# Attention sums divided in the turned layout, with the reciprocals of the denominators spread by transfers, and the third stage's front placed earlier

## The chip, the cores and the metric

The kernel runs on all 8 cores of one Trainium2 chip. The cores do not talk to each other; each takes 2 of the 16 batches with its own copy of the weights. A time is the device time in microseconds of the slowest core. The time before is the median of 3 runs, 562.36 us.

## The reference

A macaron block on x of shape (16, 1024, 256), float32. `_ffn_ref` is a mixture of 8 experts: softmax over 8 logits, the best 2 experts, their outputs added with gates. Layer norm has no scale.

```python
x = x + 0.5 * _L0_ffn_ref(_layernorm(x, axis=-1), Wg, We, be)
x = x + _L0_attn_ref(_layernorm(x, axis=-1), Wq, bq, Wk, bk, Wv, bv, Wo, bo, token_positions)
x = x + 0.5 * _L0_ffn_ref(_layernorm(x, axis=-1), Wg, We, be)
...
scores = jnp.where(causal, scores, NEG_INF)         # 16 heads of 16 columns, after rope
weights = jax.nn.softmax(scores, axis=-1)
attn = jnp.einsum('bhqk,bhkd->bhqd', weights, V)
concat = attn.transpose(0, 2, 1, 3).reshape(B, S, D)
return concat @ Wo.T + bo
```

## The kernel before

Every engine's program is written out in order by hand; semaphores tie them together. A core's 2048 tokens are 4 **units** of 512 (4 tiles of 128); units 0 and 1 are batch 0, units 2 and 3 batch 1. Products are done in two parts (a high part in a reduced format and the rest), three matmuls for one.

**First stage** (phase a): expert layer, layer norm, projections to q, k, v, rope; q and k go through DRAM.

**Second stage** (phase b): 8 **groups** of 4 heads, 4 groups a batch. For a group TensorE makes scores twice: query-major, of which VectorE takes row maxima (`dve_max`, items in `ps_lower`), and key-major (`pe_score`, in three banks of `ps_upper`), which ScalarE turns into exponentials `W` (L1287); GpSimd masks the diagonal ones; `pe_weigh` multiplies `W` with the values into a fourth bank, 17 rows a head: 16 sums and the denominator. ScalarE copies them to `O` (L1261) and SyncE stores them to the DRAM scratch `o_sums`. The maxima go back as rows of the operand `Qop` through transfers (L1101). The maxima of group g+1 are made in group g, all but the last 4. The order of a group is a string (`FIRST`, `STEADY`, `LAST`) of places: s one score block, w one weigh row, m a maximum, t a turn of maxima, o a copy of sums. The last group has 67 places, 0 to 66; scores 27 to 65 are its second half of queries. At places 21 to 28 ten matmuls that serve nothing (`SPARE`, L1316) fill the wait for the maxima rows.

**Third stage** (phase c), on swapped PSUM halves (experts in `ps_upper`, all else in `ps_lower`): per unit a front of two parts. Part n: `sp_load_unit` loads the sums `OT` and x1; `turn_sums` turns them on TensorE, three transposes a tile (L1442), `attend` on VectorE takes reciprocals (L1514) and multiplies (L1516), `turn_attn` turns the result back with 8 transposes (L483, `attn`), `a_hi` on ScalarE (L1481) and `a_lo` on VectorE (L1524) split it into parts `aT`, `proj` multiplies with Wo (24 matmuls, L495), `x2` adds x1 and takes the moments, `rs` on GpSimd (L457) and `norm` on ScalarE (L464) give the normed unit `xnc`. Part v: `turn` of `xnc` (8 transposes, L483), `hi`, `lo`, `router` (6 matmuls), `logits_out`, `logits`, `top`, `gap` (the gates), `gates`, `gates_out`, `bias`, `acc` (the accumulator set, L617). Then come the experts: per tile 4 blocks of 6 matmuls of 512 columns (`pe_experts`, two blocks a call), combined by VectorE (`dve_combine`) and summed by GpSimd.

Where the front stands is set by two tables. `N_STAGES` and `V_STAGES` give each piece an offset, `N_START` and `V_START` the place in the last group at which part n of units 0 and 1 and part v of unit 0 begin; pieces at places beyond 66 run behind the group (`front_rest`), in order of place. The experts of unit 0's first tile are the pieces `first0` and `first1`. The fronts of units 1 (v), 2 and 3 are written between the experts in the loop over u in `program`: part v of unit u+1 and part n of unit u+2. An expert block of a tile waits for the combine of the tile before it.

## Time and profile before

| | |
|---|---|
| three runs | 561.15, 562.36, 588.02 us, median 562.36 |
| the profiled execution | 559.05 us; slowest core (5) 557.3 us from first to last instruction |
| cores | 553.0 to 557.3 us, mean granted TensorE clock 0.949 to 0.966 |
| busy, share of the span | PE 92%, VectorE 79%, ScalarE 46%, GpSimd 34% |
| chain that ended last | PE 66%, DVE 17%, POOL 4%, ACT 3%, issue 3%, DMA 3% |

The span starts with the first instruction of the core, so 1.75 us of the 559.05 lie around it. On the time axis of core 5 the last group begins at about 393 us and ends with its last weigh rows at 429.7; the loop over the experts runs from there to 547, and 10 us of last combine, sum, store and end follow. PE is TensorE, DVE VectorE, ACT ScalarE, POOL GpSimd, SPq the DMA queue of SyncE. PEclk is the granted clock as a share of 2.4 GHz. A matmul's length in a row contains a modelled end that overlaps the next; the distance between starts is what it costs.

### The profile page before, as it was taken

How to read it: one execution, taken by the hardware profiler on the slowest of the kernel's cores; microseconds unless marked ns; L12 is line 12 of the kernel's file. 1: busy time of each engine (PE TensorE's matmuls, PEld its weight loads, DVE VectorE, ACT ScalarE, POOL GpSimd, SP SyncE). 2: the span in 40 equal slices, each digit the busy share in tenths (PEclk: the TensorE clock that was granted, in tenths of full speed). 3: DMA queues.
4: the chain of work that ended last, by engine and by line, in shares of the span. 5: the costliest groups of instructions: out<-in, count | busy, mean ns of one | idle time of the engine just before them, and what ended most of it. 6: DMA issues, size and time to landing. Idle time of an engine off the chain costs nothing.

```text
span 557.3 us, 8585 instructions; the slowest of 8 cores (553.0 to 557.3 us)
## 1 busy us (share of the span) xinstructions
PE 513.5 (92%) x2890; PEld 338.1 (61%) x2890; DVE 439.2 (79%) x1245; ACT 257.1 (46%) x593; POOL 189.8 (34%) x244
## 2 busy tenths in 40 slices
PE   1789999999967889999999999999999899999997
PEld 1567888888845444544444444445344678788885
DVE  4598998787867987998999989898423788787865
ACT  3531452422324147786878787878575231213000
POOL 7112455181785444342424213131134021302111
PEclk9999999999958588998999999999998999999999
DMA  7810206058766668260917171014000220201010
GB/s 169 236 39 16 61 20 208 1 153 138 219 172 94 197 88 116 37 100 23 186 33 109 32 106 21 4 23 150 17 14 6 55 79 5 73 0 39 1 48 28
DMA packets 28844, 43.41 MB, mean 78 GB/s; under 512 B 4280, under 2 KB 20512, under 8 KB 28032
## 3 DMA queue, kind: packets, MB, share of 16 engines
q1 hardware_dynamic: 28416, 42.76, 34.9%
q8 instruction: 23, 0.38, 0.3%
q14 instruction: 21, 0.17, 0.1%
q0 software_dynamic: 384, 0.10, 0.1%
HBM read 25.58 MB, written 16.91 MB: 76 GB/s over the span
## 4 chain that ended last, share of the span: by engine, by line
PE 66%; DVE 17%; POOL 4%; ACT 3%; issue 3%; DMA 3%; SPq 1%; POOLq 0%; DVEq 0%; ACTq 0%
PE ps_upper L495 20%; PE ps_lower L495 15%; DVE ps_lower L1223 9%; PE ps_upper L1362 9%; PE ps_upper L1346 9%; PE ps_lower L1332 7%; DMA rawE<-in_L_ffn_We_dram 2%; POOL Qop L1146 2%; ACT W L1287 2%; PE ps_lower L483 1%; PE ps_lower L1442 1%; PE ps_upper L483 1%; POOL V L1169 1%; DVE mx L1223 1%; DVE rot L896 1%
## 5 line engine op out<-in xcount | busy, mean ns | idle before, releaser
L1223 DVE CUSTOM_DVE_ANT_0 ps_lower<-ps_lower,mask 128x128 f32<-128x128 f32 (+7 forms) x256 | 186.9, 788 | 29.3 <-PE ps_lower L1332 28.1
L1287 ACT ACTIVATE W<-ps_upper 128x512 f32<-128x512 f32 (+3 forms) x384 | 160.6, 500 | 55.6 <-PE ps_upper L1346 54.5
L1332 PE MATMUL ps_lower<-Kop,Qop 64*128 64x512 f32 (+2 forms) x384 | 112.5, 409 | 12.0 <-DVE mx L1223 9.9
L1346 PE MATMUL ps_upper<-Qop,Kop 64*128 64x512 f32 (+2 forms) x384 | 115.3, 424 | 1.8 <-DMA Qop<-mT 1.0
L1206 POOL TENSOR_SCALAR_AFFINE_SELECT W<-W 128x512 f32<-128x512 f32 x64 | 40.6, 635 | 163.4 <-ACT W L1287 163.4
L495 PE MATMUL ps_lower<-We,xTa 128*128 128x512 f32 x384 | 94.4, 400 | 0.4 <-DVE We L428 0.4
L1346 PEld LDWEIGHTS ps_upper<-Qop,Kop 64*128 64x128 f32 x384 | 58.9, 188 | 57.5 <-ACT W L1287 47.7
L495 PE MATMUL ps_upper<-We,xTc 128*128 128x512 f32 x384 | 92.8, 398 | 0.0
L1362 PE MATMUL ps_upper<-W,V 128*32 128x512 f32 (+3 forms) x768 | 82.4, 519 | 1.3 <-ACT O L1261 0.4
L1332 PEld LDWEIGHTS ps_lower<-Kop,Qop 64*128 64x128 f32 x384 | 61.7, 197 | 34.2 <-DVE mx L1223 26.8
L495 PEld LDWEIGHTS ps_lower<-We,xTa 128*128 128x128 f32 x384 | 71.9, 190 | 17.5 <-DVE We L428 1.1
L495 PEld LDWEIGHTS ps_upper<-We,xTc 128*128 128x128 f32 x384 | 71.4, 188 | 16.7
L631 DVE SCALAR_TENSOR_TENSOR accc<-ps_upper,gates,accc 128x256 f32<-128x256 f32 x64 | 30.8, 480 | 19.3 <-PE ps_upper L495 19.0
L631 DVE SCALAR_TENSOR_TENSOR acca<-ps_lower,gates,acca 128x256 f32<-128x256 f32 x64 | 30.7, 479 | 11.2 <-PE ps_lower L495 11.1
L1362 PEld LDWEIGHTS ps_upper<-W,V 128*32 128x32 f32 x768 | 18.2, 111 | 32.2 <-issue 23.0
L1223 DVE DVE_READ_ACCUMULATOR2_ANT mx<- 128x1 f32 x256 | 36.2, 141 | 0.0
L645 POOL TENSOR_TENSOR accc<-accc,oddc 128x256 f32<-128x256 f32 x16 | 11.8, 738 | 67.6 <-DVE oddc L638 67.6
L457 POOL TENSOR_TENSOR rs<-ve,nhalf 128x4 f32<-128x4 f32 x12 | 12.3, 1022 | 51.8 <-DVE nmean L451 51.8
L645 POOL TENSOR_TENSOR acca<-acca,odda 128x256 f32<-128x256 f32 x16 | 11.7, 739 | 41.6 <-DVE odda L638 41.6
L638 DVE SCALAR_TENSOR_TENSOR oddc<-ps_upper,gates,oddc 128x256 f32<-128x256 f32 x48 | 22.8, 475 | 0.0
L638 DVE SCALAR_TENSOR_TENSOR odda<-ps_lower,gates,odda 128x256 f32<-128x256 f32 x48 | 22.8, 475 | 0.0
L823 ACT ACTIVATE raw<-ps_upper,bqk 128x512 f32<-128x512 f32 x16 | 11.0, 687 | 18.6 <-PE ps_upper L495 18.6
(142 smaller groups left out, 572.8 us busy)
## 6 DMA issues: line engine op xcount, KB each, us to landing
q_split<-part SPq DMA_DIRECT2D x16, 256.0 KB, 3.0
k_split<-part SPq DMA_DIRECT2D x16, 256.0 KB, 3.3
Qop<-q_split SPq DMA_DIRECT2D x16, 256.0 KB, 6.4
Kop<-k_split SPq DMA_DIRECT2D x16, 256.0 KB, 7.4
rawE<-in_L_ffn_We_dram SPq DMA_DIRECT2D x8, 256.0 KB, 9.2
x<-acca SPq DMA_DIRECT2D x4, 512.0 KB, 3.0
v<-V SPq DMA_DIRECT2D x4, 512.0 KB, 4.6
Qop<-q_split SPq DMA_DIRECT2D x16, 128.0 KB, 7.0
```

Of the source, the lines that this page charges most:

```text
L457: own.done(pool.tensor_tensor(ln.rs[:], ln.ve[:], self.mem.nhalf[:], ALU.pow))
L483: ins = pe.transpose(s.psW[:, bank, (k * 2 + i) * P:(k * 2 + i + 1) * P], src[:, 2 * pair + i, k * P:(k + 1) * P], self.mem.ident[:])
L495: ins = pe.matmul(out, stationary(a, k), moving(b, k), start=(n == 0), stop=(n == total - 1))
L631: own.done(dve.scalar_tensor_tensor(out=acc, in0=s.psE[:, c, 0:D], scalar=gates[:, i, 2 * c:2 * c + 1], in1=acc, op0=ALU.mult, op1=ALU.add))
L638: ins = dve.scalar_tensor_tensor(out=odd, in0=s.psE[:, c, D:2 * D], scalar=gate, in1=odd, op0=ALU.mult, op1=ALU.add)
L645: pool.tensor_tensor(acc, acc, s.odd[u % 2][:, i, :], ALU.add).then_inc(s.summed, 1)
L1206: pool.affine_select(out=W, in_=W, compare_op=ALU.is_ge, fill=0.0, base=0, pattern=[[0, HG], [1, P]], channel_multiplier=-1).then_inc(s.ke ...
L1223: dve.tensor_tensor_reduce(tile, tile, m.mask[:, S - w:S], 1.0, LOWEST, ALU.add, ALU.max, m.mx[:, column:column + 1]).then_inc(s.maxed, 1)
L1287: act.activation(m.W[r % SLOTS][:, HEADS[h], c0:512], self.small_bank("score", row * HG + h)[:, c0:512], ACT.Exp, scale=float(DK) ** -0.5) ...
L1332: ins = pe.matmul(s.psM[:, to:to + cols], m.Q[n][half_of(h), item // HALF, h % PAIRS, qt % 4 * P:(qt % 4 + 1) * P], m.K[n][half_of(h), h % ...
L1346: pe.matmul(self.small_bank("score", row)[:, c:512], K[half_of(head), head % PAIRS, kt * P:(kt + 1) * P], Q[half_of(head), j, head % PAIRS ...
L1362: ins = pe.matmul(s.psO[32 * h:32 * h + 32, c0:512], m.V1[g % 2][:, kt, h, :], m.W[r % SLOTS][:, h, c0:512], start=(kt == KEY_TILES[j][0]) ...
```

## The change

The sums stay in the layout in which they were made, heads by rows and tokens along the row, which is also the layout that the projection wants. Both turns are gone. The denominators are stored apart (`o_dens`); once a batch's four groups are stored they are loaded as a 128x128 tile `den_flat`, inverted in one instruction, stored (`o_reciprocals`), and loaded for each unit by 8 transfers that repeat each row on 16 partitions (`den_rows`). `attend` is two multiplications of 128x512 in SBUF, for all 4 tiles; `a_hi` and `a_lo` read `OT` in SBUF. The tables of places are new, and in the loop `proj` and `x2` stand one expert call later.

```diff
-N_START, V_START = (23, 75), (83,)
+N_STAGES = {"attend": 0, "bias": 8, "a_hi": 10, "a_lo": 13, "proj": 17, "x2": 23, "rs": 34, "norm": 38}
+V_STAGES = {"turn": 0, "hi": 3, "lo": 4, "router": 5, "logits_out": 7, "logits": 8, "top": 8, "gap": 11, "gates": 14,
+            "gates_out": 14, "first0": 15, "bias": 16, "acc": 16, "first1": 17}
+N_START, V_START = (9, 50), (55,)
...
+    def sp_load_dens(self, sp, b):
+        for n in range(2):
+            sp.wait_ge(self.b.o_stored[n], self.O_STORES * GROUPS // 2 * (b + 1))
+        sp.dma_start(self.mem.den_flat[:], self.od[b].rearrange("g h n -> (g h n)").rearrange(
+            "(p n) -> p n", p=P)).then_inc(self.c.den_loaded, 16)
+    def sp_store_reciprocals(self, sp, b):
+        sp.wait_ge(self.c.den_ready, b + 1)
+        sp.dma_start(self.rd[b].rearrange("h n -> (h n)").rearrange("(p n) -> p n", p=P),
+                     self.mem.den_flat[:]).then_inc(self.c.den_stored, 16)
+    def dve_reciprocals(self, dve, b):
+        m, s = self.mem, self.c
+        dve.wait_ge(s.den_loaded, 16 * b + 16)
+        dve.reciprocal(m.den_flat[:], m.den_flat[:]).then_inc(s.den_ready, 1)
...
-        sp.dma_start(m.OT[v % 2][:, 0:self.whole, :], src[0:self.whole * P].rearrange(
-            "(c p) n -> p c n", p=P)).then_inc(s.o_loaded[v % 2], 16)
...
+        sp.dma_start(m.OT[v % 2][:], sums[:, cols].rearrange("(c p) n -> p c n", p=P)).then_inc(s.o_loaded[v % 2], 16)
+        for h in range(H // KC):
+            sp.dma_start(m.den_rows[v % 2][h * DK:(h + 1) * DK], dens[h::H // KC, cols].partition_broadcast(
+                DK)).then_inc(s.o_loaded[v % 2], 16)
...
+        def attend(n):
+            dve.wait_ge(s.o_loaded[n % 2], self.O_LOADS * (n // 2 + 1))
+            sums, dens = m.OT[n % 2], m.den_rows[n % 2]
+            for k in range(KC):
+                dve.tensor_tensor(sums[:, k, :], sums[:, k, :], dens[:, k, :], ALU.mult).then_inc(s.attn_ready, 1)
...
@@ SyncE
             for g in range(ALL_GROUPS):
                 self.sp_step_b(sp, g)
+                if g == GROUPS:
+                    self.sp_load_dens(sp, 0)
+                if g == GROUPS + 1:
+                    self.sp_store_reciprocals(sp, 0)
...
             self.sp_store_sums(sp, ALL_GROUPS - 1)
+            self.sp_load_dens(sp, 1)
+            self.sp_store_reciprocals(sp, 1)
@@ TensorE, loop over u
-                if n:
-                    n_stages["turn0"](u + 2)
-                    n_stages["turn1"](u + 2)
...
-                    n_stages["turn2"](u + 2)
-                    n_stages["turn3"](u + 2)
...
-                    n_stages["turn_a"](u + 2)
...
                 self.pe_experts(pe, c, u, 2, 1)
-                if n:
-                    n_stages["proj"](u + 2)
                 if v:
                     v_stages["bias"](u + 1)
                 self.pe_experts(pe, c, u, 3, 0)
+                if n:
+                    n_stages["proj"](u + 2)
                 self.pe_experts(pe, c, u, 3, 1)
@@ VectorE
+                if g == GROUPS:
+                    self.dve_reciprocals(dve, 0)
             self.front_rest(front)
+            self.dve_reciprocals(dve, 1)
...
                 self.dve_combine(dve, c, own_c, u, 1, 1)
                 if n:
+                    n_stages["attend"](u + 2)
+                self.dve_combine(dve, c, own_c, u, 2, 0)
+                if n:
                     n_stages["a_lo"](u + 2)
-                self.dve_combine(dve, c, own_c, u, 2, 0)
                 self.dve_combine(dve, c, own_c, u, 2, 1)
-                if n:
-                    n_stages["x2"](u + 2)
                 if v:
                     v_stages["acc"](u + 1)
                 self.dve_combine(dve, c, own_c, u, 3, 0)
+                if n:
+                    n_stages["x2"](u + 2)
                 self.dve_combine(dve, c, own_c, u, 3, 1)
```

What the tables do to ScalarE in the second half of the last group and behind it: rows named `W` are exponentials of four heads, `aT` is `a_hi`, `O` the copy of the last sums, `xnc` `norm`, `xTc` `hi`, `lT` `logits_out`, `e_69` `gap`. Before:

```order
L1287 ACTIVATE W_176<-ps_upper 128x256 x4
L1481 ACTIVATE aT_141<-ps_lower 128x2x256 x2
L1287 ACTIVATE W_173<-ps_upper 128x512 x4
L1287 ACTIVATE W_174<-ps_upper 128x384 x4
L1287 ACTIVATE W_175<-ps_upper 128x512 x4
L1287 ACTIVATE W_176<-ps_upper 128x512 x4
L1261 ACTIVATE O_178<-ps_upper 128x512
L464 ACTIVATE xnc<-Xc_136,nb_83,rs_82 128x256 x4
L524 ACTIVATE xTc_101<-ps_lower 128x2x256 x2
L1481 ACTIVATE aT_141<-ps_lower 128x2x256 x2
L547 ACTIVATE lT<-ps_lower 32x128 x4
```

The same engine and place in the changed kernel:

```order
L1283 ACTIVATE W_177<-ps_upper 128x256 x4
L460 ACTIVATE xnc<-Xc_136,nb_83,rs_82 128x256 x4
L1283 ACTIVATE W_174<-ps_upper 128x512 x4
L1283 ACTIVATE W_175<-ps_upper 128x384 x4
L1283 ACTIVATE W_176<-ps_upper 128x512
L520 ACTIVATE xTc_101<-ps_lower 128x2x256 x2
L1283 ACTIVATE W_176<-ps_upper 128x512
L1484 ACTIVATE aT_142<-OT_139 128x512 x2
L1283 ACTIVATE W_176<-ps_upper 128x512 x2
L543 ACTIVATE lT<-ps_lower 32x128 x4
L1283 ACTIVATE W_177<-ps_upper 128x512 x4
L587 ACTIVATE e_69<-gap 128x4
```

`norm` of unit 0, `hi`, `a_hi` of unit 1 and `logits_out` now stand between the exponentials; `a_hi` of unit 0 moved to the first half.

VectorE behind the last group, from the last row of `top` on: `accc_107` from `ps_lower` is `acc` of unit 0, `Xc_137` and the rows behind it are `x2` of unit 1, `den_flat` the new reciprocal, `accc_107` from `ps_upper` the first combine. Before:

```order
L586 TENSOR_TENSOR Gw<-gates_73,Gh 128x4x8
L1532 TENSOR_TENSOR Xc_137<-ps_lower,Xc_137 128x512 x2
L440 BN_STATS st_78<-Xc_137 128x6 x4
L446 BN_AGGR mv_79<-st_78 128x2 x4
L450 TENSOR_SCALAR ve_80<-mv_79 128x4
L451 TENSOR_SCALAR nmean_81<-mv_79 128x4
L617 TENSOR_TENSOR accc_107<-ps_lower,Xc_136 128x512 x2
L631 SCALAR_TENSOR_TENSOR accc_107<-ps_upper,gates_73,accc_107 128x256
```

In the changed kernel:

```order
L582 TENSOR_TENSOR Gw<-gates_73,Gh 128x4x8
L613 TENSOR_TENSOR accc_107<-ps_lower,Xc_136 128x512 x2
L1530 TENSOR_TENSOR Xc_137<-ps_lower,Xc_137 128x512 x2
L436 BN_STATS st_78<-Xc_137 128x6 x4
L442 BN_AGGR mv_79<-st_78 128x2 x4
L446 TENSOR_SCALAR ve_80<-mv_79 128x4
L447 TENSOR_SCALAR nmean_81<-mv_79 128x4
L1406 RECIPROCAL den_flat<-den_flat 128x128
L627 SCALAR_TENSOR_TENSOR accc_107<-ps_upper,gates_73,accc_107 128x256
```

`acc` of unit 0, which waits for the bias matmuls, moved ahead of `x2` of unit 1, and the reciprocal stands between `x2` and the first combine.

SyncE's queue behind the last group, up to the loads of unit 2. Before:

```order
L1111 DMA o_sums<-O_178 16x1024 x4
L1112 DMA o_sums<-O_178 4x1024
L1406 DMA OT_138<-o_sums 128x2x512
L1408 DMA OT_138<-o_sums 16x512
L1412 DMA Xc_136<-x 128x4x256
```

In the changed kernel:

```order
L1107 DMA o_sums<-O_179 16x1024 x4
L1108 DMA o_dens<-O_179 4x1024
L1393 DMA den_flat<-o_dens 128x128
L1399 DMA o_reciprocals<-den_flat 128x128
L1421 DMA OT_138<-o_sums 128x2x512
L1423 DMA den_rows_140<-o_reciprocals 16x2x512 x8
L1427 DMA Xc_136<-x 128x4x256
```

Two dependent transfers and the reciprocal came ahead of the loads, and a unit's sums take 9 issues in place of 2.

## Rows read from the trace of the kernel before

**Rows 1.** Stretches: length; PE, PEld, DVE, ACT, POOL busy (count); PEclk, DMA share, GB/s.

```profile
404.40:425.50 21.10, 20.08 (x125) 10.28 (x125) 6.74 (x20) 14.57 (x34) 6.09 (x10) 1.00 0.04 7
425.50:429.70 4.20, 4.20 (x26) 1.00 (x25) 0.00 (x0) 0.98 (x2) 3.65 (x6) 0.59 0.00 0
429.70:447.70 18.00, 15.28 (x91) 12.10 (x88) 13.96 (x54) 7.68 (x19) 1.23 (x2) 1.00 0.24 51
...
451.90:469.00 17.10, 17.10 (x93) 14.23 (x92) 14.27 (x52) 2.63 (x8) 2.89 (x5) 1.00 0.00 1
```

**Rows 2.** Timeline, PE, last group and behind: start, length, engine, line, operation, count [idle before].

```profile
425.49 4.24 PE L1362 MATMUL ps_upper<-W,V 128*32 128x384 f32 x24
429.66 1.13 PE L1442 MATMUL ps_lower<-ident,OT 128*128 128x128 f32 x6
...
437.87 3.07 PE L495 MATMUL ps_lower<-Wo,aT 128*128 128x256 f32 x24
...
441.53 3.03 PE L495 MATMUL ps_upper<-We,xTc 128*128 128x512 f32 x12
...
447.67 1.30 PE L483 MATMUL ps_lower<-ident,xnc 128*128 128x128 f32 x8
...
450.47 1.63 PE L495 MATMUL ps_lower<-xTc,Wg 128*128 128x512 f32 x6 [0.59 <-DVE xTc L532]
```

**Rows 3.** Timeline, ACT, last group and behind it.

```profile
422.94 3.54 ACT L1287 ACTIVATE W<-ps_upper 128x512 f32<-128x512 f32 x7 [0.29 <-PE ps_upper L1346]
...
432.92 1.09 ACT L524 ACTIVATE xTc<-ps_lower 128x512 fp32r<-128x512 f32 x2 [0.56 <-PE ps_lower L483]
...
446.18 2.08 ACT L464 ACTIVATE xnc<-Xc,nb,rs 128x256 f32<-128x256 f32 x4 [4.10 <-POOL nb L459]
```

**Rows 4.** Timeline, DVE, start of the last group, and x2 of unit 1.

```profile
394.83 1.10 DVE L1223 CUSTOM_DVE_ANT_0 ps_lower<-ps_lower,mask 128x896 f32<-128x896 f32 x1 [0.43 <-PE ps_lower L1332]
...
441.29 1.28 DVE L1532 TENSOR_TENSOR Xc<-ps_lower,Xc 128x512 f32<-128x512 f32 x2
...
444.54 0.16 DVE L451 TENSOR_SCALAR nmean<-mv 128x4 f32<-128x4 f32 x1
```

**Rows 5.** Timeline, DVE: the same SBUF addition in the first stage, twice.

```profile
141.39 0.69 DVE L896 TENSOR_TENSOR rot<-prod,prod 128x512 f32<-128x512 f32 x1
...
143.44 1.67 DVE L896 TENSOR_TENSOR rot<-prod,prod 128x512 f32<-128x512 f32 x1
```

**Rows 6.** Stretches of the first stage's end, columns as in Rows 1.

```profile
154.90:157.90 3.00, 0.07 (x3) 0.06 (x1) 1.96 (x14) 0.00 (x0) 1.77 (x4) 0.66 0.95 293
157.90:169.20 11.30, 10.13 (x28) 7.19 (x28) 6.27 (x24) 3.96 (x7) 9.88 (x8) 0.50 0.72 153
```

**Rows 7.** Timeline, PE, in the loop over the experts.

```profile
454.73 1.07 PE L1442 MATMUL ps_lower<-ident,OT 128*128 128x128 f32 x6
455.74 0.33 PE L552 MATMUL ps_lower<-ident,lT 128*128 128x128 f32 x1
...
476.98 1.03 PE L483 MATMUL ps_lower<-ident,xnc 128*128 128x128 f32 x8
477.77 3.04 PE L495 MATMUL ps_upper<-We,xTc 128*128 128x512 f32 x12
```

**Rows 8.** Groups by line and shape: operation, count, busy us, mean ns, idle before.

```profile
L1514 DVE RECIPROCAL rc<-ps_lower 128x16 f32<-128x16 f32 x16 | 4.0, 252 | 14.2 <-PE ps_lower L1442 14.1
...
L570 DVE RECIPROCAL g<-den 128x4 f32<-128x4 f32 x8 | 1.4, 178 | 0.3
```

**Rows 9.** Timeline, SyncE's DMA queue: start and length of issue.

```profile
382.25 0.40 SPq L1406 DMA_DIRECT2D OT<-o_sums  x1
...
399.53 2.65 SPq L1101 DMA_DIRECT2D Qop<-mT  x4
...
430.43 1.68 SPq L1111 DMA_DIRECT2D o_sums<-O  x4
```

**Rows 10.** DMA view of the span: issues, KB each, median us to landing.

```profile
OT<-o_sums SPq DMA_DIRECT2D x4, 512.0 KB, 4.1
```

More of the change, by code:

```diff
@@ L179 @@
            "project_v": 15, "lo_q": 17, "lo_k": 18, "hi_k": 21}
-N_STAGES = {"attend0": 0, "turn0": 0, "turn1": 6, "turn2": 7, "turn3": 9, "attend1": 10, "attend2": 13,
-            "attend3": 16, "turn_a": 21, "a_hi": 25, "bias": 28, "proj": 32, "a_lo": 42, "rs": 49, "x2": 52,
-            "norm": 66}
-V_STAGES = {"turn": 7, "hi": 14, "lo": 15, "router": 16, "logits": 19, "gates": 28, "first0": 30, "top": 34,
-            "logits_out": 41, "acc": 46, "gap": 48, "bias": 48, "gates_out": 50, "first1": 50}
-N_START, V_START = (23, 75), (83,)
+N_STAGES = {"attend": 0, "bias": 8, "a_hi": 10, "a_lo": 13, "proj": 17, "x2": 23, "rs": 34, "norm": 38}
+V_STAGES = {"turn": 0, "hi": 3, "lo": 4, "router": 5, "logits_out": 7, "logits": 8, "top": 8, "gap": 11, "gates": 14,
+            "gates_out": 14, "first0": 15, "bias": 16, "acc": 16, "first1": 17}
+N_START, V_START = (9, 50), (55,)
 SPARE = {21: 1, 22: 3, 24: 1, 26: 2, 27: 2, 28: 1}
@@ L287, in place @@
         c.X = [token_tiles(c0, f"Xc{h}") for h in range(2)]
-        self.sums = H * (DK + 1)
-        self.whole, self.rest = self.sums // P, self.sums % P
-        m.OT = [c0.take(f"OT{h}", [P, self.whole + 1, UNIT]) for h in range(2)]
-        m.attn = token_tiles(c0, "attn")
+        m.OT, m.den_rows = ([c0.take(f"{n}{h}", [P, KC, UNIT]) for h in range(2)] for n in ("OT", "den_rows"))
         m.aT = turned_parts(c0, "aT")
@@ L1466, in first @@
             self.pe_experts(pe, s, 0, 0, half)
-        n_stages = {f"turn{i}": lambda n, i=i: turn_sums(n, i) for i in range(TILES)}
-        return ({**n_stages, "turn_a": turn_attn, "proj": proj},
+        return ({"proj": proj},
                 {"turn": lambda v: self.pe_turn_unit(pe, s, v), "router": lambda v: self.pe_router(pe, s, v),
@@ L1478, in a_hi @@
         def a_hi(n):
[L1479 to L1482 removed]
+            if n > 0:
+                act.wait_ge(s.proj, 2 * n)
+            for k in range(KC):
+                act.wait_ge(s.attn_ready, KC * n + k + 1)
+                act.activation(m.aT[0][:, k, :], m.OT[n % 2][:, k, :], ACT.Copy).then_inc(s.a_hi, 1)
         def norm(n):
@@ L1506, in dve_front @@
         m, s = self.mem, self.c
[L1508 to L1525 removed]
+        def attend(n):
+            dve.wait_ge(s.o_loaded[n % 2], self.O_LOADS * (n // 2 + 1))
+            sums, dens = m.OT[n % 2], m.den_rows[n % 2]
+            for k in range(KC):
+                dve.tensor_tensor(sums[:, k, :], sums[:, k, :], dens[:, k, :], ALU.mult).then_inc(s.attn_ready, 1)
+        def a_lo(n):
+            if n > 0:
+                dve.wait_ge(s.proj, 2 * n)
+            for k in range(KC):
+                dve.wait_ge(s.a_hi, KC * n + k + 1)
+                dve.tensor_tensor(m.aT[1][:, k, :], m.OT[n % 2][:, k, :], m.aT[0][:, k, :].bitcast(F32),
+                                  ALU.subtract).then_inc(s.a_lo, 1)
         def x2(n):
@@ L1542, in acc @@
             self.dve_acc_set(dve, s, v)
-        n_stages = {f"attend{i}": lambda n, i=i: attend(n, i) for i in range(TILES)}
-        return ({**n_stages, "a_lo": a_lo, "x2": x2},
+        return ({"attend": attend, "a_lo": a_lo, "x2": x2},
                 {"lo": lambda v: self.dve_lo(dve, s, v), "top": lambda v: self.dve_router(dve, s, own, v), "acc": acc})
```

76 lines of the change are left out of this document (18 added, 58 removed).

## The prediction

> **What bounds the kernel now.** The profiled execution took 559.05 us; the sum below is made against that. I first looked at busy time by stretch [rows 1]. From 451.9 on TensorE is busy all the time at full clock: whatever is taken from it there counts in full. The stretch 429.7 to 447.7, behind the last group, is 18.0 us of which TensorE works 15.3; here chains between engines decide. In the last group TensorE looks busy for 20.1 of 21.1 us, but ScalarE works 14.6 of them, and a score block waits when its bank is still read. So I went through the timelines of TensorE [rows 2], ScalarE [rows 3] and VectorE [rows 4], laid the change's places on them, and asked at each place who waits.
>
> **The start of the last group.** `attend` of unit 0 comes to place 9, between the first and the second of VectorE's last four maxima. The other three run without a gap from 394.83 on [rows 4], and TensorE waits for them with the turn of the maxima. New are two multiplications of 128x512 in SBUF: 0.69 us each by the nearest row, 1.67 where the same operation ran slow [rows 5]; less the 0.43 that VectorE idles there anyway, and the overlap of the two: **+0.8** (0.8 to 2.9). The Trainium skill, "SBUF — State Buffer", section "Who interferes with whom", says that a VectorE instruction with two SBUF inputs contends with a GpSimd one that reads SBUF; before, `attend` and `a_lo` read PSUM. By that rule the masks and bias additions of GpSimd would bring the 1.67 us case, and the result would be 2 us higher than mine.
>
> `proj` of unit 0 (3.07 us, like unit 1's [rows 2]) moves from place 55 to place 26, where TensorE waits for nothing and ScalarE has nothing left to do; its own inputs (`a_hi` at 19, `a_lo` at 22) are ready about 2 us earlier. One turn of sums (0.6) goes. Score block 27 then starts at 407.7 in place of 404.4. The ten filler matmuls stay, although the wait that they fill is now filled by `proj`.
>
> **The second half of the last group.** ScalarE's exponentials of 512 columns come every 0.5 us (7 in 3.54 [rows 3]); 20 of the 32 of this half are that wide, the others 0.2 to 0.45: 13.8, and the copy of sums 0.6. New between them are `norm` 2.08, and `hi`, `a_hi`, `logits_out` of 1.09 each [rows 3]: 5.35. ScalarE thus has 19.7 us. TensorE, at 0.24 us for 512 columns (12 expert matmuls in 2.86), has some 6 for scores, 7.4 for weighing and 2.6 for `turn`, `router`, `logits`, 16 together: **ScalarE becomes the bound**. Two waits come on top, since `router` waits for `lo` and `logits` for four small copies: 1.1 and 1.7 us. Walking place by place from 407.7: block 57 is exponentiated at +14.9, block 65 at +23.4, and the three last weigh rows end at +24.9, at **432.6**. Before, they ended at 429.66 [rows 2]: **+2.9**, with the 0.8 in it. The clock fell to half from about 425 on before [rows 1]; the weighing there took 4.2 us in place of 2.8. I leave that out on both sides, which is good for 1.4 either way.
>
> **Behind the last group.** TensorE has `proj` of unit 1 (3.07), `gates` (0.15), `first0` (2.86 by starts, row 3.03), `bias`, `first1` [rows 2]. All fine so far: `first1` ends at 442.0, against 447.67 before. But VectorE's order is now `acc` of unit 0, then `x2` of unit 1, and `acc` waits for `bias`, behind `first0`. So: 432.6 + 3.05 + 0.15 + 2.86 + 0.4 = 439.05, `acc` 1.3, and `x2` begins at **440.3**; before, it began at 441.29 [rows 4]. From there to the turn of `xnc` is serial: 3.4 to the end of `nmean` [rows 4], 1.5 for GpSimd until `norm` starts at 446.18 [rows 3], 1.05 for half of it: 6.0. The turn starts at **446.3**, against 447.67: **-1.4**. All that left TensorE here (the ten turns of units 0 and 1, 5.6 us by the prices of the loop below) and more returns as 4.3 us of idling in front of this turn.
>
> **The clock behind that idling.** At the end of the first stage TensorE stood idle for 3.0 us, fell to half clock within it, and stayed there for 11.3 us in which it was busy 10.1 [rows 6]. The new gap is longer, and what follows (turn, router, experts) is dense; I price 5 us of work at half speed: **+2.5** (0 to 5.5).
>
> **The loop.** Six transposes cost 1.01 between starts, eight 0.79 [rows 7]. For unit 2 the turns of tiles 2 and 3 and of `attn` go, where TensorE is the bound: 1.8. The turns of its tiles 0 and 1 stood in the wait for `lo` (`router` 2.8 us behind the turn [rows 2]): nothing. For unit 3 all go: 2.8. **-4.6.** Against that, `proj` stands one call (2.86) later, and `x2` behind `combine(3,0)`. From `proj`'s end to the next turn TensorE has two calls, 5.7 us; the chain needs 0.3 + 0.7 + 2.3 + 1.5 + 1.05 = 5.9, and the second half of `norm` another 0.5: **+0.6** each for the turns of units 2 and 3, **+1.2** (0 to 3). VectorE has two products a unit where it had four, and four reciprocals less; it is no bound.
>
> **The reciprocals.** Their instruction is not in the trace. 128x4 takes 0.178, 128x16 0.252 [rows 8]: at least 0.25, and by the slope 0.95. I take 0.9, as it is the same operation. Batch 0's stands in VectorE's row of maxima behind group 4, where maxima run without a gap: **+0.5** (0 to 0.95); its load was issued some 5 us before. Batch 1's stands behind `x2` of unit 1, ahead of the first combine, in time that VectorE waits for `hi` anyway: 0.
>
> **The transfers.** For units 0 and 1 22 issues stand where 6 stood, about 0.45 us each [rows 9]: 10 us from 382.25, done by 392.5, and the maxima rows that SyncE sends next are issued at 399.53 [rows 9]. 0. Batch 1: stores issued from 433.4 (before 430.43 [rows 9]), stored and reloaded by 439.5; the reciprocal waits for VectorE, not for them, and ends at 446; store 2.5, then nine issues of 0.45 and 4.1 or somewhat more to landing [rows 10]: 457. `attend` of unit 2 comes up at 460.7. 0, with 3.7 us of cover. If it fails, `a_hi`, `gates_out` behind it on ScalarE, and TensorE's `bias` follow one for one.
>
> **Sum:** -1.4 + 2.5 - 4.6 + 1.2 + 0.5 = -1.8, 557.25 us against 559.05. The median of the runs shown is 3.3 higher than the profiled execution; with the same offset, **560.5 us**.
>
> **The rivals.** (1) *TensorE stays the bound.* If exponentials and front overlap better than I walked, the group ends at about 429.2, the turn starts at 442.9, and with full clock behind a shorter gap and no late turns in the loop the sum is -4.8 - 4.6 + 0.5 = -8.9: 553.5; down to 550 if the old half-clock piece (1.4) and fillers' cost go too. For it: TensorE's real work in this half is only 16 us. Against: ScalarE's count has no room, and `acc` ahead of `x2` holds in every case. (2) *Slower: half clock from the last group on.* TensorE's share of work in its second half falls from some 80% to 65%. If the clock falls in it and stays through the gap, 16 us of work become 32 against 24.9 that the group takes: +7, plus 3 for the rest: 570. It decides if the clock falls before about 418. For it: before, it fell at 425 without any gap in the row [rows 1]; against: it held 1.0 for the 21 us ahead. (3) *Batch 1's denominators are late*: 8 small transfers a unit land later than 457; 4 us more than my count are needed before anything happens, a further 3 give 563.5. (4) *The removed turns cost nothing*, since chains decide everywhere: refuted from 451.9 on, where TensorE never idles.
>
> **How the numbers follow.** My forecast (554 to 566) has 0.62, rival 1 0.18, rival 2 0.14, rival 3 0.04, rival 4 0.02. The range 552 to 568 leaves out the ends of rivals 1 and 2 and some of the rest, about 0.2. A measurement can tell about 2%, 11 us: below 551.1 or above 573.6. Faster 0.09 (half of rival 1), slower 0.06 (the end of rival 2), the same 0.85.
>
> **What would show it.** Right: the last three weigh rows end at 431 to 434; a gap of 3.5 to 5 us on TensorE between `first1` and the turn of `xnc`, put down to `norm`, with half clock behind it; `norm`, `hi`, `logits_out` in the last group with TensorE idle beside the latter two; `x2` of unit 1 begins behind `acc`, at about 440; in the loop a short wait before each turn of `xnc`, and from the first router on some 3.4 us less than before. Wrong: a group that ends before 430, a clock below 1.0 in 405 to 425, `attend` of unit 2 waiting for a transfer.

## The result, and the profile after

The changed kernel takes **567.64 us** (median of five runs, 565.37 to 574.24) against 561.15 of the kernel before, run beside it: a ratio of **1.011, 95% interval 1.008 to 1.014**. It is slower, not by 2%, but by more than its measurement is uncertain. Forecast were 560.5 us (552 to 568) and a small gain: the time lies just inside the range, the direction is the other one. In some executions one half of the chip runs slower at a lower clock (two of these five, 571.43 and 574.24 us, and 588.02 of the kernel before); the ratios leave them out.

In the profiled executions the eight cores took 558.5 to 563.6 us (before 553.0 to 557.3); their mean rose by 6.7 us, from 555.0 to 561.7. I cut the span at events found in every core's timeline: the turns of the maxima of groups 5, 6 and 7 (counted from 0, so 7 is the last; two turns there), taken where VectorE begins to write their operand `NB`, the end of the last weigh rows, the turn of `xnc` of unit 1, its router, the turns of `xnc` of units 2 and 3, the end. The stretches of core 5, before (349.6 to 376.9 is left out, and the row for 429.7 to 447.7 stands in [rows 1]):

```profile
322.20:349.60 27.40, 26.82 (x197) 13.37 (x194) 24.32 (x69) 21.25 (x53) 6.75 (x12) 1.00 0.40 60
...
376.90:398.10 21.20, 20.41 (x141) 9.43 (x139) 16.70 (x34) 16.37 (x39) 3.81 (x6) 1.00 0.33 104
398.10:429.70 31.60, 30.17 (x181) 13.99 (x180) 7.78 (x24) 18.37 (x43) 10.51 (x16) 0.95 0.05 10
...
447.70:450.50 2.80, 2.17 (x16) 1.50 (x14) 1.68 (x4) 1.75 (x4) 0.00 (x0) 1.00 0.96 335
450.50:477.00 26.50, 26.50 (x133) 21.77 (x134) 22.90 (x78) 4.71 (x12) 7.64 (x12) 1.00 0.08 24
477.00:508.20 31.20, 31.20 (x159) 25.50 (x158) 25.42 (x82) 5.80 (x14) 6.20 (x9) 1.00 0.05 18
508.20:557.30 49.10, 45.10 (x199) 36.15 (x197) 31.98 (x90) 2.64 (x8) 5.90 (x8) 0.98 0.10 33
```

The same stretches after (columns as in [rows 1]: length, then busy PE, PEld, DVE, ACT, POOL, the granted clock, DMA):

```profile
322.30:351.70 29.40, 28.34 (x197) 13.66 (x195) 25.16 (x71) 21.48 (x54) 6.76 (x12) 0.94 0.41 60
...
380.30:402.40 22.10, 20.48 (x142) 9.45 (x139) 18.02 (x37) 16.40 (x40) 6.27 (x10) 1.00 0.64 144
402.40:439.60 37.20, 31.13 (x176) 14.40 (x175) 12.47 (x46) 23.20 (x56) 8.73 (x13) 0.91 0.05 8
439.60:453.20 13.60, 9.36 (x53) 7.84 (x52) 6.84 (x19) 2.06 (x5) 1.22 (x2) 0.99 0.15 30
453.20:456.80 3.60, 2.00 (x9) 1.23 (x9) 1.57 (x3) 2.08 (x4) 0.00 (x0) 0.53 0.58 166
456.80:484.70 27.90, 26.98 (x118) 21.27 (x118) 23.59 (x73) 3.81 (x11) 7.12 (x10) 0.94 0.36 93
484.70:513.90 29.20, 28.65 (x139) 23.17 (x139) 24.68 (x77) 5.90 (x15) 7.27 (x11) 1.00 0.06 19
513.90:563.60 49.70, 45.36 (x198) 36.15 (x198) 31.99 (x90) 3.54 (x10) 5.99 (x9) 0.99 0.09 32
```

As means over the eight cores, with each term of the prediction beside it. "Lost" is TensorE's busy time times one minus the granted clock, added up in steps of 1 us: the time that the work would not have taken at full clock.

| stretch | before | after | difference | predicted |
|---|---|---|---|---|
| turn of group 5 to turn of group 6 | 27.4 | 29.5 | +2.1 | +0.5 |
| group 6 to first turn of group 7 | 27.2 | 27.4 | +0.2 | 0 |
| first to second turn of group 7 | 21.3 | 22.1 | +0.8 | +0.8 |
| to the end of the last weigh rows | 31.6 (idle 1.2, lost 2.3) | 39.1 (idle 5.7, lost 6.0) | **+7.5** | +2.1 |
| to the turn of `xnc` of unit 1 | 17.9 | 13.5 (idle 4.2) | -4.5 | -4.3 |
| to the turn of unit 2 | 29.3 (lost 0) | 31.2 (lost 2.9) | +1.9 | +1.3 |
| to the turn of unit 3 | 31.2 | 29.2 | -2.0 | -2.2 |
| to the end | 49.1 | 49.7 | +0.6 | 0 |

So one stretch carries the miss, and a second one (the first) adds to it. What the large one looks like on core 0, where the clock fell to half four times (once, once and twice in these rows) and came back each time:

```profile
396.50:409.00 12.50, 11.13 (x55) 7.15 (x54) 3.75 (x8) 3.85 (x10) 1.24 (x3) 0.73 0.14 24
409.00:423.00 14.00, 12.92 (x72) 5.28 (x71) 2.66 (x11) 11.57 (x27) 3.05 (x5) 0.88 0.00 1
423.00:437.80 14.80, 11.38 (x52) 4.31 (x50) 6.05 (x28) 8.15 (x19) 4.48 (x6) 0.77 0.00 0
```

TensorE's timeline of core 5 after, at the end of the last group and behind it:

```profile
429.08 2.51 PE L491 MATMUL ps_lower<-xTc,Wg 128*128 128x512 f32 x6 [1.65 <-ACT xTc L520]
...
434.45 0.33 PE L548 MATMUL ps_lower<-ident,lT 128*128 128x128 f32 x1 [1.72 <-ACT lT L543]
...
435.49 4.11 PE L1358 MATMUL ps_upper<-W,V 128*32 128x384 f32 x24
...
453.16 2.10 PE L479 MATMUL ps_lower<-ident,xnc 128*128 128x128 f32 x8 [4.24 <-ACT xnc L460]
456.76 2.90 PE L491 MATMUL ps_lower<-xTc,Wg 128*128 128x512 f32 x6 [1.50 <-DVE xTc L528]
```

The router waits 1.65 us and the logits 1.72 us (forecast: 1.1 and 1.7), the turn 4.24 (forecast: 4.3). The turn takes 2.10 us where it took 1.30 [rows 2]. And VectorE there, `acc` ahead of `x2`, then batch 1's reciprocal:

```profile
445.92 1.29 DVE L613 TENSOR_TENSOR accc<-ps_lower,Xc 128x512 f32<-128x512 f32 x2 [7.17 <-PE ps_lower L604]
447.13 1.28 DVE L1530 TENSOR_TENSOR Xc<-ps_lower,Xc 128x512 f32<-128x512 f32 x2
...
450.44 0.94 DVE L1406 RECIPROCAL den_flat<-den_flat 128x128 f32<-128x128 f32 x1
```

### The profile page after: what moved, and what is told of

The parts are those of the page before. It is cut to its first block, busy times and chain, and to the rows that moved or that the text cites. A ratio compares the mean times of both kernels' runs of the same rounds, so it can differ in the third digit from the quotient of the medians.

```text
span 563.6 us, 8437 instructions; the slowest of 8 cores (558.5 to 563.6 us)
## 1 busy us (share of the span) xinstructions
PE 512.1 (91%) x2810; PEld 333.7 (59%) x2810; DVE 438.8 (78%) x1223; ACT 256.9 (46%) x593; POOL 191.9 (34%) x244
## 3 DMA queue, kind: packets, MB, share of 16 engines
q1 hardware_dynamic: 30400, 44.99, 37.6%
## 4 chain that ended last, share of the span: by engine, by line
PE 59%; DVE 21%; ACT 5%; issue 4%; POOL 4%; DMA 3%; SPq 2%; POOLq 0%; DVEq 0%; ACTq 0%
PE ps_lower L491 16%; PE ps_upper L491 14%; PE ps_upper L1358 10%; DVE ps_lower L1219 9%; PE ps_upper L1342 9%; PE ps_lower L1328 7%; ACT W L1283 3%; DMA rawE<-in_L_ffn_We_dram 2%; ACT xnc L460 1%; PE ps_upper L479 1%; POOL Qop L1142 1%; DVE oddc L634 1%; DVE mx L1219 1%; DVE accc L627 1%; DVE rot L892 1%
## 5 line engine op out<-in xcount | busy, mean ns | idle before, releaser
L1342 PE MATMUL ps_upper<-Qop,Kop 64*128 64x512 f32 (+2 forms) x384 | 117.2, 430 | 2.9 <-ACT W L1283 1.8
L1342 PEld LDWEIGHTS ps_upper<-Qop,Kop 64*128 64x128 f32 x384 | 60.1, 191 | 59.6 <-ACT W L1283 48.7
L1358 PE MATMUL ps_upper<-W,V 128*32 128x512 f32 (+3 forms) x768 | 86.1, 540 | 1.7 <-POOL W L1202 0.8
L491 PEld LDWEIGHTS ps_lower<-We,xTa 128*128 128x128 f32 x384 | 72.2, 191 | 17.9 <-DVE We L424 1.4
L641 POOL TENSOR_TENSOR accc<-accc,oddc 128x256 f32<-128x256 f32 x16 | 12.4, 782 | 54.6 <-DVE oddc L634 54.6
L641 POOL TENSOR_TENSOR acca<-acca,odda 128x256 f32<-128x256 f32 x16 | 11.7, 739 | 39.9 <-DVE odda L634 39.9
L460 ACT ACTIVATE xnc<-Xc,nb,rs 128x256 f32<-128x256 f32 x16 | 8.3, 590 | 31.0 <-POOL nb L455 31.0
```

Of the source, the lines that this page charges most:

```text
L460: ins = act.activation(ln.xn[:, i, :], src[:, i, :], ACT.Identity, scale=ln.rs[:, i:i + 1], bias=ln.nb[:, i:i + 1])
L491: ins = pe.matmul(out, stationary(a, k), moving(b, k), start=(n == 0), stop=(n == total - 1))
L641: pool.tensor_tensor(acc, acc, s.odd[u % 2][:, i, :], ALU.add).then_inc(s.summed, 1)
L1342: pe.matmul(self.small_bank("score", row)[:, c:512], K[half_of(head), head % PAIRS, kt * P:(kt + 1) * P], Q[half_of(head), j, head % PAIRS ...
L1358: ins = pe.matmul(s.psO[32 * h:32 * h + 32, c0:512], m.V1[g % 2][:, kt, h, :], m.W[r % SLOTS][:, h, c0:512], start=(kt == KEY_TILES[j][0]) ...
```

## The experiments

Each kernel is the changed one with the edit shown, beside the kernel before on the same chip. Ratios are to the kernel before, with 95% intervals; the changed kernel's is 1.011. Cores differ by some us within an execution, so stretches are means over the eight cores of the profiled execution.

**e1, batch 0's reciprocal ahead of the second half's maxima.**

```diff
-                if g == GROUPS: self.dve_reciprocals(dve, 0)      # behind step 4
+            if g == GROUPS and (kind, r, k) == ("max", 1, 18):    # inside it
+                self.dve_reciprocals(dve, 0)
```

> Only batch 0's reciprocal moves on VectorE: from the end of group 4's items to a point inside group 5's, ahead of the 19th maximum of group 6, where VectorE waited about 1.05 us for TensorE. Theory (the reciprocal's 0.95 us in a row of maxima without gaps starves TensorE, whose clock then falls): from the first turn of maxima of group 5 to that of group 6 a core needs 27.3 to 27.7 us again, as in the kernel before, in place of 29.3 to 30.5; the whole 1.5 to 2.5 us less than the changed kernel. Rival (the reciprocal costs its own length wherever it stands, or the transfers around it cost it): 28.5 us or more for that stretch, at most 1 us gained.

583.7 us, **1.042** (1.036 to 1.047). The waits of VectorE in 300 to 370 us, and two stretches around them, core 5:

```profile
DVE den_flat L1408 <- DMA den_flat<-o_dens: 10.7, 1, 10.7
```

```profile
328.00:338.00 10.00, 1.71 (x17) 0.89 (x13) 0.00 (x0) 2.01 (x6) 0.00 (x0) 0.76 0.71 114
338.00:348.00 10.00, 7.96 (x38) 4.22 (x39) 7.06 (x12) 4.24 (x9) 0.63 (x1) 0.56 0.00 0
```

The load is issued at 336.4 and lands 1.8 us later; asked for at 327.5, it stopped the whole row. So it says nothing of the reciprocal's own price, except that in the changed kernel the load lands only 0.3 us before VectorE comes to it on core 5 (1.2 to 3.1 on the others): the place has little cover. Both theories of the expectation missed.

**e2, `acc` of unit 0 behind `x2` of unit 1.**

```diff
-"gates_out": 14, "first0": 15, "bias": 16, "acc": 16, "first1": 17}
+"gates_out": 14, "first0": 15, "bias": 16, "acc": 19, "first1": 17}
```

> One number of the tables changes: acc of unit 0 goes from place 71 to 74, behind x2 of unit 1 on VectorE. Theory (acc waits for bias, behind the first expert blocks, and holds up x2 and all that follows): x2 begins at proj's end, 4.5 us earlier; the 4.2 us gap on TensorE ahead of the turn of unit 1's normed rows closes to under 0.5 us, and with it the half clock behind it goes. Whole: 4.5 to 6.5 us less than the changed kernel. Rival (the norm chain is bound elsewhere, or acc then holds up the first combines): the gap shrinks but the first router comes less than 3 us earlier, at most 3 us gained.

562.43 us, **1.003** (0.999 to 1.006). Core 3, TensorE, behind the last group:

```profile
443.17 2.97 PE L491 MATMUL ps_upper<-We,xTc 128*128 128x512 f32 x12
445.97 1.12 PE L479 MATMUL ps_lower<-ident,xnc 128*128 128x128 f32 x8
448.67 1.64 PE L491 MATMUL ps_lower<-xTc,Wg 128*128 128x512 f32 x6 [1.59 <-DVE xTc L528]
```

The 4.2 us of idling are gone (9.0 us from the weigh rows to the turn in place of 13.5), the router follows in 2.7, and no half clock stands behind. One number in the table is worth some 0.8% of the kernel.

**e3, 14 throwaway matmuls in the waits of the last group's second half.**

```diff
+MORE = {51: 2, 60: 6, 63: 6}
+            if g == ALL_GROUPS - 1 and place in MORE:
+                pe.wait_ge(self.c.x2_ready, 2)
+                self.pe_filler(pe, self.c.psW[:, 2, :], MORE[place])
```

> 14 matmuls of 512 columns that serve nothing are added on TensorE in the second half of the last group, into a free bank: 2 at place 51, 6 ahead of the router (place 60), 6 ahead of the logits (place 63), where TensorE waited 1.65 and 1.72 us. Theory (the half is long because idle TensorE loses its clock once to three times a core): the clock stays 1.0 through it on most cores and the stretch from the last turn of maxima's VectorE rows to the end of weighing falls from a mean of 38.6 us to 33.5 to 35.5, although work is added; whole 2.5 to 5 us less. Rival (ScalarE's own work makes the length, the clock is a by-product): the stretch stays within 1 us of 38.6 or grows by the fillers.

569.52 us, 1.012 (1.007 to 1.018). In the half idling fell from 5.7 to 2.3 us and work lost to half clock from 6.0 to 3.0 (0 on three cores, 7.9 on one): 36.5 us in place of 39.1. The clock does follow the idling there, in part. The gain isn't shown in the time. In the profiled execution four cores stayed at another clock through the loop (core 0):

```profile
466.00:560.00 94.00, 94.00 (x392) 79.01 (x392) 68.58 (x196) 12.09 (x29) 15.45 (x22) 0.81 0.08 26
```

**e4, in the loop `proj` ahead of `bias` and `x2` ahead of `acc`, as before the change.** The cut shows TensorE's half of the edit; VectorE's `x2` moves likewise.

```diff
                 self.pe_experts(pe, c, u, 2, 1)
+                if n: n_stages["proj"](u + 2)
                 if v: v_stages["bias"](u + 1)
                 self.pe_experts(pe, c, u, 3, 0)
-                if n: n_stages["proj"](u + 2)
```

> Only the loop over the experts: proj ahead of bias and x2 ahead of acc again, as in the kernel before. Theory (one call later makes x2 late for the next turn): the turns of units 2 and 3 take 0.8 us in place of 1.7, each without a wait; whole 1.5 to 2.5 us less than the changed kernel. Rival (proj now comes too early for the split of unit 2's sums, whose loads are late): TensorE waits at proj of unit 2 for a_lo, 1 to 3 us, and the gain is below 0.5 us.

575.15 us, **1.025** (1.021 to 1.029). TensorE's waits from 450 to 520, core 0:

```profile
PE ps_lower L491 <- DVE aT L1522: 4.0, 2, 2.2
```

`proj` comes before `a_lo` is done, 2 us a unit, which is more than the 0.6 that its late place costs (the last stretch of the table is 49.1 us again here, on the six cores at full clock). The change's place is the right one.

**e5, batch 0's reciprocal one place later,** behind the last four maxima of the row, where VectorE has a gap.

```diff
+            if g == GROUPS + 1 and (kind, r, k) == ("max", 1, 0):
+                self.dve_reciprocals(dve, 0)
```

> The changed kernel with one edit: VectorE's reciprocal of batch 0's denominators stands one place later, behind the last four maxima of its row and ahead of the first maximum of the next half, where VectorE idled 0.80 us in the kernel before. Run e1 put it eight maxima earlier, and VectorE stood 10.7 us for the load, which lands at about 338; so this time it goes the other way. Theory (the 0.95 us in front of four maxima of 896 columns starves TensorE's scores, and the clock falls behind that): the stretch from the first half's turn of group 5 to that of group 6 takes 27.3 to 28.0 us on all cores (it took 29.3 to 30.4), no half clock in it, and the kernel is 1 to 2.5 us faster than the changed one, about 566. Rival (the 0.95 us starve TensorE wherever they stand): 29.3 or more, and 567.6. The place of the store, some 20 us behind, doesn't move.

The stretch from group 5's turn to group 6's takes 27.2 us on six cores and 28.7 on two (mean 27.6, changed kernel 29.5), so the theory on the place holds. This is core 3, at full clock:

```profile
327.10:354.40 27.30, 26.72 (x198) 13.45 (x195) 25.18 (x70) 21.29 (x54) 6.75 (x12) 1.00 0.38 61
```

But the time is 571.26, 1.016 (1.011 to 1.022): the 1.9 us don't show. In the profiled execution cores 4 and 5 ran the loop at 0.81; the other six took 560.1 us on average, the changed kernel's eight 561.7.

**e6, the front set back to about where it stood before the change.** Division, transfers and missing turns stay.

```diff
-N_START, V_START = (9, 50), (55,)
+N_START, V_START = (38, 82), (90,)
```

> The changed kernel with the third stage's front set back to about where it stood before (one edit, of the two tables of starts): `proj` of unit 0 at place 55, `x2` of unit 1 ahead of `acc`, turn, router and logits of unit 0 behind the group; the division in its own layout, the reciprocals and the missing turns stay. Theory (the front inside the last group is what costs: 4.7 us of TensorE's idling and 3.5 us of half clock in the group's second half, and 4.2 us of idling behind it): the second half of the last group takes 31 to 33 us (changed kernel 34 to 41), the turn of `xnc` of unit 1 comes 14 to 17 us behind its end at full clock, and the time is 553 to 559, below the kernel before. Rival (the division, the transfers and the removed turns themselves cost, wherever the front stands): the second half still takes 36 or more, or the time stays at 564 to 568.

564.04 us, **1.001** (0.998 to 1.004). Core 3, the last group's second half and what follows to the turn of unit 1:

```profile
400.50:429.60 29.10, 26.98 (x160) 11.82 (x159) 7.46 (x20) 18.24 (x43) 9.44 (x14) 0.94 0.08 17
429.60:449.20 19.60, 13.68 (x71) 10.67 (x68) 11.43 (x46) 7.60 (x19) 2.64 (x5) 0.91 0.09 18
```

The half takes 29.4 us on average, idle 2.0 and lost 2.1, 9.7 less than in the changed kernel. That settles what costs there: the front, not the division. But behind the group it takes 20.0 us where the kernel before took 17.9, with 5.5 idle instead of 2.7 and 2.5 lost to half clock instead of none. The half and the stretch behind it together take 49.4 us, before 49.5: the turns had stood in waits of a chain; without them TensorE idles. So here too only the loop's turns pay.

**e7, the load of X ahead of those of `den_rows`.**

```diff
         sp.dma_start(m.OT[v % 2][:], ...)
+        sp.dma_start(s.X[v % 2][:], rows(self.x1_v, v)).then_inc(s.x1_loaded[v % 2], 16)
         for h in range(H // KC): sp.dma_start(m.den_rows[v % 2][...], ...)
-        sp.dma_start(s.X[v % 2][:], rows(self.x1_v, v)).then_inc(s.x1_loaded[v % 2], 16)
```

> The changed kernel with one edit: for units 2 and 3 SyncE issues the load of X ahead of the eight loads of `den_rows`, not behind them. In the changed kernel GpSimd's bias of unit 2 waited 12.2 us for that load and ran at 464.1 to 467.0, beside `top` of unit 1 on VectorE, whose small instructions took 1.4 us more in all. Theory (GpSimd's addition beside them stretches them, and the load made it so late): bias of unit 2 starts some 3.6 us earlier, at about 460.5, `top` is shorter by about 1.4 us, and from the router of unit 1 to the turn of unit 2 it takes 26.5 to 26.9 us (27.5 to 28.1); 567.6 becomes about 566.7. Rival (the bias, 2.9 us long, only meets other work of VectorE, or `top` is slow for another reason): 27.3 or more and no change. Against both: `den_rows` come 0.45 us later each, under 1 us of cover lost of some 3.

The changed kernel, core 5: SyncE's queue, GpSimd's bias of unit 2, and three instructions of `top` of unit 1 beside it:

```profile
453.40 4.38 SPq L1423 DMA_DIRECT2D den_rows<-o_reciprocals  x8
457.83 0.42 SPq L1427 DMA_DIRECT2D Xc<-x  x1
...
464.10 2.89 POOL L1502 TENSOR_TENSOR Xc<-Xc,bo 128x256 f32<-128x256 f32 x4 [12.18 <-DMA Xc<-x]
...
464.81 0.74 DVE L562 CAST top<-i 128x8 f32<-128x8 uint32 x1
466.42 0.65 DVE L573 TENSOR_TENSOR G<-hot,g 128x64 f32<-128x64 f32 x1
467.11 0.63 DVE L576 TENSOR_TENSOR gates<-G 128x32 f32<-128x32 f32 x1
```

The same in e7, 3.6 us earlier against its turn of `xnc` (455.3 there, 453.2 above):

```profile
462.58 2.84 POOL L1502 TENSOR_TENSOR Xc<-Xc,bo 128x256 f32<-128x256 f32 x4 [8.53 <-DMA Xc<-x]
...
466.68 0.17 DVE L562 CAST top<-i 128x8 f32<-128x8 uint32 x1
467.72 0.22 DVE L573 TENSOR_TENSOR G<-hot,g 128x64 f32<-128x64 f32 x1
467.98 0.19 DVE L576 TENSOR_TENSOR gates<-G 128x32 f32<-128x32 f32 x1
```

On the four cores that ran the loop at full clock, router of unit 1 to turn of unit 2 takes 26.3 us (changed kernel 26.9 to 28.1, mean 27.6): 1.3 us gained, a little more than expected, and 1.1 against the five of its cores that lost as little to half clock. The time itself, 572.15 or 1.015 (1.010 to 1.020), doesn't show it. The other four cores had 0.81 in the loop; but also the one execution of e3, e5 and e7 each in which no pair of cores had a mean clock below 0.92 took 565.51, 568.84 and 568.08 us, no less than the changed kernel's 565.37 to 567.64. By itself none of the three gains is shown in the time.

**e8, e2 and in the last group the router, logits and `top` three places further back.**

```diff
-"router": 5, "logits_out": 7, "logits": 8, "top": 8, "gap": 11,
+"router": 8, "logits_out": 10, "logits": 11, "top": 11, "gap": 12,
```

> Run e2 (`acc` behind `x2`) with one more edit: inside the last group the router stands three places further behind `lo`, and the logits' copy, turn, `top` and `gap` three to one places further back, so that score blocks lie where TensorE stood 1.65 us ahead of the router and 1.72 us ahead of the logits. Theory (those waits are of the chain and can be filled): the second half of the group has about 3 us of idling on TensorE in place of 5.8 (of them none of over 1 us ahead of router and logits), takes 34 to 37 us in place of 38.6 on average, and the time is 2 to 4 us below e2's 562.4: 558.5 to 560.5. Rival (ScalarE is the bound in that half, so the idling only moves to the score blocks): the half takes 38 or more and the time stays at 562 to 563.

559.73 us, **0.998** (0.994 to 1.001), 2.7 us below e2. TensorE's waits in 395 to 440, core 5:

```profile
PE ps_upper L1342 <- ACT W L1283: 1.8, 3, 1.0
PE ps_lower L548 <- ACT lT L543: 1.7, 1, 1.7
```

The router's wait is gone, the logits' is not, and of the 1.65 us one comes back as a wait for ScalarE's exponentials: both theories have their part. The half takes 37.6 us (e2 39.6); idling in it fell only from 5.0 to 4.5 us.

**e9, 15 throwaway matmuls in the gap ahead of the turn of unit 1,** with `acc` ahead of `x2` as in the changed kernel.

```diff
+        if s is self.c and v == 1:
+            self.pe_filler(pe, s.psW[:, 0, :], 15)
```

The turn's wait for `acc_set` stands ahead of these lines.

> The changed kernel with one addition: 15 throwaway matmuls of 512 columns (3.7 us at full clock) between `first1` and the turn of `xnc` of unit 1, where TensorE stands idle for 4.2 us. Their results go to a bank that the turn then overwrites; the chain to the turn stays as it is. Theory (the idling itself costs nothing there, the half clock behind it does): the turn of `xnc` takes 1.3 us in place of 2.1, the router follows 2.7 to 2.8 us behind the turn in place of 3.6, and no half clock lies between the router and the turn of unit 2 (1.5 us of work lost to it now), so 1.5 to 2.5 us are gained on every core; and cores that stay at a granted clock of 0.81 through the whole loop, 21 of 92 pairs of cores in the runs with this gap so far (the changed kernel, e1, e3, e4, e5, e7) against 3 of 80 in e2 and e8, which have none, become rare. Time 563.5 to 566. Rival (the half clock comes from what lies ahead of the gap or from the dense work behind it, not from the idling): turn 2.1 and router at 3.6 as before, 567 to 569.

586.49 us (four executions, 572.91 to 605.81) against 561.88. The recount of what the expectation gives as 21 of 92 pairs is 25 of 108. Three stretches of core 5: the end of the filled gap, what follows, the loop:

```profile
449.00:453.90 4.90, 3.74 (x19) 2.53 (x17) 3.10 (x12) 2.57 (x5) 1.23 (x2) 1.00 0.19 35
454.00:460.00 6.00, 4.55 (x14) 3.71 (x15) 2.81 (x7) 1.65 (x5) 0.00 (x0) 0.72 0.96 212
466.00:560.00 94.00, 93.55 (x390) 78.27 (x389) 69.42 (x202) 12.13 (x29) 15.32 (x21) 0.81 0.08 26
```

The turn is at full clock now, but the clock falls behind it (0.72 from 454 to 460), and the router is again 2.9 us long: the 4.2 us of idling are not needed for the fall. TensorE still waited 0.8, 0.3 and 1.5 us there; in e2, which has one wait of 1.6, it did not fall. Three of the four pairs of cores in the profile ran the loop at 0.81. The theory fell in the half that mattered: here throwaway work did not take the place of a shorter chain.

**e10, the mended faults together: e8, e5 and e7.**

> The mended faults together: e8's places (`acc` behind `x2`, router and logits further back), e5's place of batch 0's reciprocal, e7's load of X ahead of `den_rows`. Theory (they lie in different stretches and add up): e8's 559.7, less 1.0 to 1.6 in front of group 6 (27.2 to 28.7 us from turn to turn there), less 0.5 to 1 from the router to the turn of unit 2 (25.3 to 26 us on all cores; it was 25.3 to 27.4): 557.5 to 558.5, that is 3 us below the kernel before. Rival (what is gained ahead of the last group only changes where the clock falls in it): no better than e8, 559 to 561.

557.36 us (12 runs), **0.996** (0.993 to 0.998). It beats both kernels, the changed one by 1.5%; against e8 the intervals overlap. The time came as expected, but not by the parts expected. All cores take 27.2 us to group 6's turn (e8 28.9), but the last group's second half loses 6.9 us to half clock (e8 5.9), and from router to turn of unit 2 it takes 26.7 on average (e8 26.4): nothing gained. Core 3 shows why not. `top` of unit 1 comes earlier here than in e7, with no gap ahead of it, and GpSimd's bias of unit 2 lies beside it again:

```profile
453.67 0.17 DVE L562 CAST top<-i 128x8 f32<-128x8 uint32 x1
453.86 2.89 POOL L1504 TENSOR_TENSOR Xc<-Xc,bo 128x256 f32<-128x256 f32 x4 [11.06 <-DMA Xc<-x]
455.48 0.65 DVE L573 TENSOR_TENSOR G<-hot,g 128x64 f32<-128x64 f32 x1
```

On core 0 of e8 the bias begins just behind `top`, the product takes 0.23 us, and the stretch 25.4.

**e11, e10 and `attend` behind the last maximum** (`"attend": 6` in place of 0).

> Run e10 with one more edit: `attend` of unit 0 (and of unit 1) stands six places later, behind VectorE's last maximum in place of between the first and the second of the last four. Theory (two multiplications of 1.5 us in all ahead of the last three maxima delay the turn of the maxima, and TensorE's idling of 1.4 us there brings the half clock of the second half): from first to second turn of the last group 21.3 us in place of 22.1; the second half has less work at half clock than e10's (5 us or so on average); 1 to 3 us below e10. Rival (unit 0's copies and differences are then late for `proj` of unit 0, and TensorE waits for them): a wait of over 1 us ahead of `proj`, and the same time as e10 or up to 1 us more.

559.33 us, 0.997 (0.994 to 1.001). First to second turn 21.3 us as expected, work lost in the second half 3.9 us in place of 6.9; but idling there 6.3 in place of 4.1. What is gained in front is waited for behind.

**e12, e10 and 13 throwaway matmuls in the second half** (2 at place 51, 4 at 60, 7 at 66).

> Run e10 with 13 throwaway matmuls of 512 columns in the waits of the last group's second half (2 at place 51, 4 at 60, 7 at 66, ahead of the logits). Theory (half clock in this half follows TensorE's idling): on average at most 3 us of work lost to half clock in the half (e8 5.9), which takes 34 to 36 us (e8 34.5 to 41.5), and 1 to 3 us below e10. Rival (ScalarE is the bound and the fillers of 0.24 us each, 0.49 at half clock, stand in the way of scores as often as they fill a wait; e3 gained 2.5 us in the half and nothing in the time): the time of e10 within 1 us, or worse.

558.1 us, **0.994** (0.991 to 0.997), not to be told from e10. Idling 2.0 us; lost to half clock 10.8 or more on three cores, 0 to 4.3 on five. The half takes 33.8 to 42.6 us: neither theory says why these three.

## Why the prediction was wrong, step by step

- **Start of the last group** (+0.8): right, 22.1 us against 21.3; e6 and e11, with `attend` elsewhere, have 21.3 again. The multiplications took 0.91 and 0.68 us, not 1.67.
- **Second half of the last group** (weigh rows 2.1 us later, beyond the 0.8): this step failed; it measured +7.5. What is missing is the clock: the 5.4 us are the 6.0 lost to half clock in the changed kernel, less 0.6. The walk itself nearly held: counted from the second `NB`, score block 27 starts 10.5 us behind (9.4 without the work lost to half clock; walked were 8.8), and from there to the end of the weigh rows it takes 28.6 (23.8; walked 24.9). That the two misses nearly cancel is luck. ScalarE's work was counted right, 19.5 us between block 27 and the last exponentials (forecast 19.7), and the router and the logits wait as forecast. But "ScalarE becomes the bound" is too strong: it stands 6.1 us in that time waiting for score blocks, so the two engines wait for each other in turn. What failed is "I leave that out on both sides". It was left out on one: the walk is at full clock, but 429.66, from which it is subtracted, has the half clock of before in it. Without the lost work the half takes 33.1 us against 29.3, +3.8, and the clock took 6.0 us in place of 2.3, +3.7. Rival 2 named it, though not as it came: on core 0 the clock was 0.73 from 396.5 to 409, but it did not stay down. e6 shows that the front's place is the cause of both parts; that idling brings the falls is shown in part (e3), and why some cores lose 0 us and others 10.9 beside much the same idling (e12) is open.
- **Behind the group** (-4.3): right, -4.5 us on the mean, the same on all cores within 0.1; the idling of 4.2 us too. e2 shows that it was there to be had: -4.5 us for one number.
- **Clock behind the gap** (+2.5): right in size, 2.9 lost. Its cause was not only the gap, as e9 shows.
- **Loop** (turns -4.6, late turns +1.2): right for unit 3 (-2.0 against -2.2). From the turn of unit 1 to that of unit 2 -1.2 was forecast beside the clock; e2, where no half clock hides it, has 29.0 us against 29.3, e8's best cores 28.0. In the changed kernel `top` of unit 1 was stretched, and e7 gets 1.1 to 1.3 us back: SyncE's eight issues of `den_rows` put off the load of X, and so GpSimd's bias. I had counted the issues for `attend`, not for what is queued behind them. At the end of the loop 0.6 us more for the last turn's two waits.
- **Reciprocals** (+0.5 for batch 0): mis-sized, +2.1. The instruction took 0.95 us against an assumed 0.9, and on the four cores of e2 whose clock held there the stretch takes 28.0 us, +0.6. The rest is a fall of the clock behind it that I had not priced: e5 takes 1.9 us away by moving it by four maxima. Batch 1's 0 holds.
- **Transfers** (0): right for `attend` of unit 2; that the load for batch 0 landed with 0.3 us to spare on one core (e1) I hadn't seen.

The sum of the terms was -1.8; measured is +6.7. Of the 8.5 us between, 5.4 are the last group's second half and 1.6 the reciprocal.

## What to carry to other kernels

Removed work only pays where the engine that did it is never idle: here in the loop, 2.0 us for unit 3 and 0.3 to 1.3 for unit 2; around the last group the same turns had stood in the waits of a chain, and without them the engine waits (e6). Where a change makes a busy engine wait in many small pieces, price its clock too; and if a fall of the clock is left out, take it out of the measured side as well, and not at all if the idling differs on the two. And when issues are put into a queue, name the transfer behind them and who waits for it.
